# Decoder on eight cores: the instruction order of all four engines within a step, the lags between them and the PSUM banks are changed

### Which function is being tuned?

```python
def attn_layer(x, Wqkv, qs, ksc, Wo):            # 16 heads of 64, window 32
    q, k, v = split(x @ Wqkv)
    q, k = l2norm(q) * qs, l2norm(k) * ksc
    q = q * cos * scale + rotate_half(q) * sin * scale
    k = k * cos / scale + rotate_half(k) * sin / scale
    out = local_attention(q, k, v)               # softmax over own and previous window
    return out @ Wo

def ffn_layer(x, g, bln, W1, b1, W2, b2):
    xn = (x - mu) / sqrt(var + 1e-5) * g + bln
    a, gate = split(xn @ W1 + b1)
    return a * gelu(gate) @ W2 + b2

# every layer, on tokens whose second half is shifted by one:
x = x + attn_layer(shift_tokens(x), ...)
x = x + ffn_layer(shift_tokens(x), ...)
```

### What was edited?

No instruction of the compute is added or removed. The bodies of the four engines name the same blocks in another order, and some blocks move over a step's edge: ScalarE runs the second half of its softmax work one step later in its body, TensorE projects `(t + 1, 1, 0)` at the end of the step before, VectorE leaves `root(t, 5)` and the feed-forward root steps 4 and 5 to the start of its next body. The banks are dealt out anew. Cut to its core (the remaining hunks move VectorE's and ScalarE's blocks in the same manner):

```diff
@@ -982,11 +982,11 @@
 
     STEPS = DEPTH + 3
 
-    X_BANK, OUT_BANK, SHIFT_BANK, FT_BANK, GATE_BANK, VALUE_BANK, FOUT_BANK = 3, 6, 7, 3, 3, 4, 4
-    IDLE_BANK = 1
+    X_BANK, OUT_BANK, SHIFT_BANK, FT_BANK, GATE_BANK, VALUE_BANK, FOUT_BANK = 3, 2, 1, 3, 5, 4, 6
+    IDLE_BANK = 5
     PROJ_BANK = ((6, 2, 0), (7, 1, 5))
-    QK_BANK = ((0, 3), (3, 2))
-    SCORE_BANK, PROB_BANK, ATT_BANK = (4, 4), (0, 0), (2, 0)
+    QK_BANK = ((0, 3), (2, 6))
+    SCORE_BANK, PROB_BANK, ATT_BANK = (4, 4), (3, 0), (2, 0)
 
     def W(t, name):
         n = t // WTILES % 2
@@ -1257,100 +1257,108 @@
             if on(step - 2):
                 t = WTILES * (step - 2)
                 ffn_gate(t + 2)
+            if on(step - 1):
+                t = WTILES * (step - 1)
+                transpose_q(t, 0)
+            if on(step - 2):
+                t = WTILES * (step - 2)
                 ffn_value(t + 2)
             if on(step - 1):
                 t = WTILES * (step - 1)
-                project(t + 1, 1, 0)
-                transpose_q(t, 0)
+                transpose_k(t, 0)
                 project(t + 1, 1, 2)
-                transpose_k(t, 0)
             if on(step - 2):
                 t = WTILES * (step - 2)
                 ffn_out(t + 2)
             if on(step - 1):
                 t = WTILES * (step - 1)
+                transpose_q(t, 1)
+                scores(t, 0)
+                transpose_x(t + 2)
+                transpose_k(t, 1)
                 project(t + 1, 0, 2)
-                transpose_x(t + 2)
-                scores(t, 0)
+                project(t + 2, 0, 1)
+                scores(t, 1)
                 project(t + 2, 0, 0)
-                transpose_q(t, 1)
-                transpose_k(t, 1)
+                project(t + 2, 1, 0)
                 project(t + 2, 0, 2)
-                scores(t, 1)
-                transpose_k(t + 1, 0)
-                project(t + 2, 0, 1)
                 project(t + 2, 1, 1)
+                transpose_prob(t, 0)
                 transpose_q(t + 1, 0)
                 project(t + 2, 1, 2)
-                project(t + 2, 1, 0)
-                transpose_prob(t, 0)
+                transpose_q(t + 1, 1)
+                transpose_k(t + 1, 0)
+                transpose_k(t + 1, 1)
+                transpose_prob(t, 1)
                 scores(t + 1, 0)
                 attend(t, 0)
-                transpose_prob(t, 1)
+                attend(t, 1)
                 out_proj(t, 0)
-                transpose_q(t + 1, 1)
-                transpose_k(t + 1, 1)
-                attend(t, 1)
+                out_proj(t, 1)
                 scores(t + 1, 1)
+                transpose_k(t + 2, 0)
                 transpose_q(t + 2, 0)
-                transpose_k(t + 2, 0)
-                out_proj(t, 1)
                 transpose_k(t + 2, 1)
-                transpose_prob(t + 1, 0)
                 ffn_shift(t)
                 scores(t + 2, 0)
-                attend(t + 1, 0)
+                transpose_prob(t + 1, 0)
                 transpose_q(t + 2, 1)
                 transpose_prob(t + 1, 1)
                 scores(t + 2, 1)
+                attend(t + 1, 0)
+                attend(t + 1, 1)
                 ffn_transpose(t)
-                attend(t + 1, 1)
+                out_proj(t + 1, 0)
                 ffn_gate(t)
-                out_proj(t + 1, 0)
                 out_proj(t + 1, 1)
                 ffn_value(t)
                 transpose_prob(t + 2, 0)
...
@@ -1451,28 +1459,59 @@
             ffn_normT(t - 1)
 
         def body(step):
+            if on(step - 1):
+                t = WTILES * (step - 1)
+                store_q(t + 1, 0)
+                store_values(t + 2, 1)
+                store_q(t + 1, 1)
+                store_k(t + 1, 0)
+                store_k(t + 1, 1)
+                store_prob(t, 1)
+                store_att(t, 0)
+                store_att(t, 1)
+                exponentials(t + 1, 0)
+                store_k(t + 2, 0)
+                store_q(t + 2, 0)
+                exponentials(t + 1, 1)
+                store_k(t + 2, 1)
+                store_q(t + 2, 1)
+                store_prob(t + 1, 0)
+                store_prob(t + 1, 1)
+                exponentials(t + 2, 0)
+                store_att(t + 1, 0)
+                exponentials(t + 2, 1)
+                ffn_normT(t)
+                store_att(t + 1, 1)
+                store_gate(t)
+                store_prob(t + 2, 0)
+                store_prob(t + 2, 1)
             if on(step):
                 t = WTILES * step
                 shift_x(t)
             if on(step - 1):
                 t = WTILES * (step - 1)
...
                 squares(t, 0, 0)
-                squares(t, 1, 0)
+                squares(t, 0, 1)
+            if on(step - 1):
+                t = WTILES * (step - 1)
+                closing(t + 2)
+                ffn_normT(t + 1)
+            if on(step):
+                t = WTILES * step
                 squares(t, 1, 1)
             if on(step - 1):
                 t = WTILES * (step - 1)
-                ffn_normT(t + 1)
-                store_att(t + 2, 0)
                 store_att(t + 2, 1)
                 store_gate(t + 1)
             if on(step):
                 t = WTILES * step
-                squares(t, 0, 1)
+                squares(t, 1, 0)
                 shift_x(t + 1)
+                store_values(t, 0)
+                store_values(t, 1)
                 squares(t + 1, 0, 1)
                 squares(t + 1, 0, 0)
             if on(step - 1):
@@ -1480,53 +1519,28 @@
...
@@ -1565,32 +1579,32 @@
                 normalise_prob(t + 2, 1)
             if on(step):
                 t = WTILES * step
+                rotate(t, 1, 1)
                 rotate(t, 0, 0)
-                rotate(t, 1, 1)
+                rotate(t, 0, 1)
+                normalise(t, 0, 0)
                 rotate(t, 1, 0)
-                rotate(t, 0, 1)
                 normalise(t, 0, 1)
+                normalise(t, 1, 0)
                 normalise(t, 1, 1)
-                normalise(t, 0, 0)
                 rotate(t + 1, 0, 1)
                 rotate(t + 1, 0, 0)
-                normalise(t, 1, 0)
+                rotate(t + 1, 1, 0)
                 normalise(t + 1, 0, 0)
+                normalise(t + 1, 0, 1)
                 rotate(t + 1, 1, 1)
-                normalise(t + 1, 0, 1)
+                normalise_prob(t, 0)
+                normalise(t + 1, 1, 0)
                 normalise(t + 1, 1, 1)
...
@@ -1836,15 +1855,16 @@
                 cos_part(t + 2, 0, 1)
                 sin_part(t + 2, 0, 1)
                 prob_sum(t, 1)
+                cos_part(t + 2, 0, 0)
+                prob_inverse(t, 1)
+                square_sum(t + 2, 1, 0)
+                sin_part(t + 2, 0, 0)
+                square_sum(t + 2, 1, 1)
                 square_sum(t + 2, 0, 1)
-                prob_inverse(t, 1)
+                square_sum(t + 2, 0, 0)
                 cos_part(t + 2, 1, 1)
+                root(t + 2, 0)
                 sin_part(t + 2, 1, 1)
-                square_sum(t + 2, 1, 1)
-                score_max(t + 1, 0)
-                square_sum(t + 2, 0, 0)
...
+                add_ffn(t)
                 ffn_root(t + 1, 2)
-                add_ffn(t)
                 ffn_root(t + 1, 3)
                 ffn_root(t + 1, 4)
                 ffn_root(t + 1, 5)
                 ffn_root(t + 1, 6)
                 ffn_root(t + 1, 7)
                 ffn_norm(t + 1)
+            if on(step - 1):
+                t = WTILES * (step - 1)
+                square_sum(t, 0, 0)
+                cos_part(t, 0, 0)
+            if on(step - 2):
...
```

More of the change, by code:

```diff
@@ L1313, in body @@
                 ffn_shift(t + 1)
+                transpose_prob(t + 2, 1)
                 ffn_out(t)
-                transpose_prob(t + 2, 1)
-                closing(t + 2)
             if on(step):
@@ L1330, in body @@
                 ffn_transpose(t + 1)
-                attend(t + 2, 1)
-                ffn_gate(t + 1)
             if on(step):
@@ L1337, in body @@
                 t = WTILES * (step - 1)
-                ffn_value(t + 1)
+                attend(t + 2, 1)
+            if on(step):
+                t = WTILES * step
+                project(t, 1, 1)
+            if on(step - 1):
+                t = WTILES * (step - 1)
+                ffn_gate(t + 1)
+                ffn_value(t + 1)
+            if on(step):
+                t = WTILES * step
+                project(t, 1, 0)
+            if on(step - 1):
+                t = WTILES * (step - 1)
                 out_proj(t + 2, 0)
@@ L1341, in body @@
                 ffn_out(t + 1)
+                ffn_shift(t + 2)
             if on(step):
@@ L1344, in body @@
                 project(t, 0, 2)
[L1345 to L1349, removed]
                 transpose_x(t + 1)
@@ L1353, in body @@
                 project(t + 1, 0, 0)
+                project(t + 1, 1, 0)
             if on(step - 1):
```

(107 more changed lines are left out.)

6 lines of the change are left out of this document (removed).

### Where does the old version spend its time?

One profiled execution on the slowest core, in us unless ns is written; L12 is line 12 of the kernel. 1 busy time (PEld: TensorE's weight loads), 2 busy tenths in 40 slices (PEclk: granted clock), 3 DMA queues, 4 the chain that ended last, 5 costly groups with the idle time before them and its releaser, 6 DMA issues.

```text
span 385.4 us, 13345 instructions; the slowest of 8 cores (380.0 to 385.4 us)
## 1 busy us (share of the span) xinstructions
PE 359.1 (93%) x5187; PEld 262.3 (68%) x5187; DVE 314.6 (82%) x945; ACT 246.3 (64%) x496; POOL 224.8 (58%) x213
## 2 busy tenths in 40 slices
PE   7999997999999999999999978999998999999984
PEld 3756654688756887666887544887666887568883
DVE  3469899986899976999878978667999769998753
ACT  3546646677468687478675655676478675686841
POOL 4348658872568851589724765722788625698400
PEclk9999999999999999999999998999999999999999
DMA  6990012200038200077000391000175000121000
GB/s 151 280 337 31 3 40 58 58 3 2 2 100 257 74 4 2 0 231 200 3 2 3 84 292 55 3 3 2 29 236 167 3 3 1 43 84 31 3 9 14
DMA packets 8789, 27.96 MB, mean 73 GB/s; under 512 B 1355, under 2 KB 2456, under 8 KB 7192
## 3 DMA queue, kind: packets, MB, share of 16 engines
q1 hardware_dynamic: 8640, 27.07, 23.5%
q10 hardware_dynamic: 88, 0.04, 0.1%
HBM read 18.26 MB, written 0.20 MB: 48 GB/s over the span
## 4 chain that ended last, share of the span: by engine, by line
PE 52%; ACT 12%; issue 10%; DVE 10%; ACTq 0%; DVEq 0%
PE banks L1081 17%; PE banks L1160 8%; PE banks L1098 6%; PE banks L1128 5%; PE banks L1174 4%; PE banks L1202 4%; PE banks L1229 3%; DVE prob L1678 2%; ACT L1441 2%; ACT pbd L1418 2%; ACT pbd L1417 2%; DVE f_h L1748 2%; PE banks L1116 2%; ACT attT L1426 1%; ACT f_h L1441 1%
## 5 line engine op out<-in xcount | busy, mean ns | idle before, releaser
L1545 POOL TENSOR_TENSOR qk_c<-qk_c,qk_s 128x512 f32<-128x512 f32 x72 | 91.1, 1275 | 52.2 <-DVE qk_s L1630 51.8
L1081 PE MATMUL banks<-w_qkv,x_shift 128*128 128x512 f32 x216 | 107.6, 608 | 0.1
L1554 POOL TENSOR_TENSOR qk_c<-qk_c,nrm 128x512 f32<-128x512 f32 x72 | 73.9, 1044 | 36.0 <-DVE nrm L171 35.6
L1383 ACT ACTIVATE sq<-banks 128x512 f32<-128x512 f32 x72 | 43.3, 601 | 30.0 <-PE banks L1081 30.0
L1618 DVE TENSOR_TENSOR qk_c<-banks,rot 128x512 f32<-128x512 f32 x72 | 48.7, 676 | 11.5 <-ACT sq L1383 11.5
L1559 POOL TENSOR_TENSOR prob<-prob,pinv 128x512 f32<-128x512 f32 x36 | 37.3, 1043 | 34.3 <-DVE pinv L1689 33.9
L1081 PEld LDWEIGHTS banks<-w_qkv,x_shift 128*128 128x128 f32 x216 | 35.7, 194 | 21.0 <-issue 20.1
L1630 DVE TENSOR_TENSOR qk_s<-banks,rot 128x512 f32<-128x512 f32 x72 | 47.9, 678 | 0.0
L1639 DVE TENSOR_REDUCE ssq<-sq 128x8 f32<-128x512 f32 x72 | 47.1, 674 | 0.0
L1098 PEld LDWEIGHTS banks<-const,qk_c 128*128 128x128 f32 x288 | 33.2, 142 | 14.9 <-issue 13.4
L1160 PE MATMUL banks<-pbd,v_back 128*64 128x64 f32 x576 | 37.6, 227 | 6.1 <-ACT pbd L1418 4.3
(11 more groups left out here) (165 smaller groups left out, 657.9 us busy)
## 6 DMA issues: line engine op xcount, KB each, us to landing
w_qkv<-in_weights SPq DMA_DIRECT2D x6, 1536.0 KB, 10.4
v_back<-v_own SPq DMA_DIRECT2D x36, 192.0 KB, 2.5
weights<-in_weights SPq DMA_DIRECT2D x6, 1049.0 KB, 8.0
v_back<-v_own SPq DMA_DIRECT2D x24, 64.0 KB, 2.8
front_packed<-in_front_weights SPq DMA_DIRECT2D x1, 487.0 KB, 7.1
front_only<-in_front_consts SPq DMA_DIRECT2D x1, 384.0 KB, 12.1
front_x<-in_x SPq DMA_DIRECT2D x1, 256.0 KB, 3.6
front_only<-in_front_consts SPq DMA_DIRECT2D x1, 256.0 KB, 15.6
```

What stands on the lines that cost most here:

```text
L1081: pe.matmul(bank[b][:, :], x_shift[:, tok], w_qkv[:, t // WTILES % 2, cols], start=True, stop=True).then_inc(projected[kind][h], 1)
L1383: act.activation(sq[:, h, kind, :], bank[PROJ_BANK[h][kind]][:, :], ACT.Square).then_inc(squared[kind][h], 1)
L1545: pool.tensor_tensor(x, x, qk_s[:, kind, cols], ALU.add).then_inc(rotated[kind][h], 1)
L1554: pool.tensor_tensor(x, x, bcast(nrm[:, t % 2, h, HH * kind:HH * kind + HH], 2, DH), ALU.mult).then_inc(normed[kind][h], 1)
```

### How long did it take before?

| what | value |
|---|---|
| time, median of 3 runs | 387.92 us (386.77 to 388.07) |
| the profiled execution, slowest core | span 385.4 us (eight cores: 380.0 to 385.4) |
| TensorE matmuls busy | 359.1 us, 93% |
| VectorE busy | 314.6 us, 82% |
| ScalarE busy | 246.3 us, 64% |
| GpSimd busy | 224.8 us, 58% |
| chain that ended last | PE 52%, ACT 12%, issue 10%, DVE 10% |

### What was expected?

TensorE was taken to bound the layers. Per layer, 1.3 us added against 0.85 us removed, half the net about 0.2 us, gave 387.9 + 1.1 = 389.0 us, with a range of 382.0 to 395.0 us.

### Did it help?

Slower: a run takes 3.5% more time than it did.

The changed kernel took 400.95 us (median of 4, 400.27 to 401.66) against 388.0 us for the kernel before (4 runs beside it): a ratio of 1.0348, 95% interval 1.0326 to 1.037. That is 13 us slower, outside the predicted range.

The account below looks back on a forecast made before the run.

Parts of the forecast that it names:

- an order can give at most 8 to 9 us: Six layers: TensorE is busy 54.53 of 56 us per stretch, so reordering can gain about 1.5 us per stretch.
- also nearly full: VectorE, busy 49.77 of 56 us, was named as a reason that a late reciprocal can show up on TensorE.
- The 0.35 us waits for pbd: TensorE's waits for ACT's pbd copies before the first two attend blocks, 4.3 us in 13, should mostly go.
- the short ones for attT: Six short TensorE waits for attT, 1.1 us together, should mostly go.
- New waits of 0.4 us at an attend block: At attend(t + 1, 0), TensorE waits about 0.4 us for ACT's store_q and two pbd copies, ready after 2.35 us.
- 0.5 us more for f_h: Before ffn_out, less TensorE work after gate adds about 0.5 us to the 0.3 us a layer wait.
- Up to 0.4 us at the layer's turn: The layer's first projection may wait another 0.4 us because shift_x stands behind both store_prob pairs.
- A late reciprocal: First prob transpose comes about 1.4 us sooner after its scores, so lateness can show on TensorE; no size given.
- Half of the net: Per layer, 1.3 us added against 0.85 us removed; half the difference, about 0.2 us, was taken.
- The other side: Engines running ahead absorb new waits, the 0.85 us per layer gain is kept: 383 us; chance of faster 0.38.

### Why was the prediction wrong?

The kernel became 13 us slower (388.0 to 400.95 us). **The main cause is that VectorE's small root steps were held by GpSimd's long instructions.** The changed VectorE order puts sine parts between or right ahead of the root steps of a tile. A sine part releases a 128x512 addition on GpSimd, which takes 1.27 us, and a root step that begins beside it ends only when it ends. The first four steps of 18 tiles took 36.9 us where they took 14.5. With these steps cut to one column in the changed kernel, in the same order and on the same banks, they were not held, and the kernel took 393.5 us: 7.4 of the 13 us came back. The same cut in the kernel before changed nothing (ratio 1.0003). The cut also leaves out the norms of all but the first two tiles, and it let some of the hold through to the fifth root step (434 ns where it had taken 187).

The whole time understates the holds. In the stretches in which TensorE has no gap, that is, no idle time for which the profile shows no releaser, a layer took 53.1 to 53.4 us before, 55.9 us after and 52.9 us with the short steps. Over the first layer, four such layers and the end the change added some 14 us, and with the short steps all of it was gone.

The Trainium skill's page "SBUF — State Buffer", section "Who interferes with whom", says that a tensor_scalar can enter a two-port mode in which it contends with GpSimd for a shared pair of ports, that a VectorE instruction with both inputs in SBUF contends with a GpSimd instruction that reads SBUF, and that whoever issues first has the pair for its whole instruction while the other is blocked. By that rule, the trace agrees: the held ones are tensor_scalar on 128x32 (569 and 549 ns) and tensor_tensor with both inputs in SBUF (548 and 383 ns), and the sums, maxima and PSUM-fed products, 128x512, kept 0.67 to 0.69 us.

Point by point:

- *TensorE bounds the layers, the same matmuls stay, and an order can give at most 8 to 9 us.* True of what it can give. It left out what an order can take: the durations of the other engines' instructions were read as fixed, and VectorE's being "also nearly full" was given no price. This is the step that failed. VectorE was busy 49.77 of 56 us, and 22.4 us of held steps over 18 tiles put it on the chain of waits (39% of the span, from 10%).
- *The 0.35 us waits for pbd and the short ones for attT go.* They went: neither is left in TensorE's list of waits (4.3 and 1.1 us before).
- *New waits of 0.4 us at an attend block and 0.5 us more for f_h.* Neither came. The first rested on 2.35 us for ScalarE's copy of q and two copies of pbd, but three copies of 0.59 us make 1.77 us, less than the 1.98 us of TensorE's blocks ahead; the trace has such three copies in 1.65 us. The wait for f_h shrank from 2.9 us in seven to one of 1.3 us near the end. Why was not traced further.
- *Up to 0.4 us at the layer's turn, behind shift_x.* There was a wait of 0.47 us per turn (2.4 us in 5), but one block earlier, for VectorE's addition to the stream.
- *A late reciprocal can show up at the first transpose of the probabilities.* It did, 3.3 us in 11 waits for GpSimd's products. It was given no price, and the larger wait, 10.1 us for score_sub at the shared score banks, was not seen at all. With the four root steps not held it fell to 1.4 us (1.6 us before the change), so it came from the holds and not from sharing the bank.
- *Half of the net, 0.2 us a layer, so 389.0 us in a range of 382 to 395.* The direction was right, but not for its reasons. A layer without gaps lost 2.7 us (55.9 - 53.2), none of it in the waits that were counted at the attend block and for f_h. The range was made from waits of TensorE alone and had no room for a term on another engine.
- *The other side: the new waits are absorbed and the kernel is faster, near 383 us.* The order itself comes close to that. With short steps a layer took 52.9 us, and with the second load of a layer's weights issued one tile earlier as well the cores at full clock ended at 379.3 to 383.1 us.

The 5.3 us that the short steps left (393.5 against 388.2 us) are gaps, and they are no second cause of the 13 us. Beyond the stretches without gaps a core took 3 to 8 us in the kernel before, 1 to 8 us in the changed one and 8 to 17 us in the changed one with short steps. So the gaps cost more only when the holds were gone; why is not shown. The longest of the changed kernel is 4.3 us; it follows a stretch in which the DMA engines move 216 GB/s and has one packet of an instruction queue in it. The load of the next layer's other weights is issued 14.6 us behind the projections' load, not 7.8, and so falls into the attend and score blocks. With it issued one tile earlier the gaps of the kernel with short steps, added up by core, fell from 7.5 to 13.0 us to 3.2 to 5.8 us, on cores at a clock near 0.92. That TensorE lacked instructions because their fetch stood behind this load is inferred from this; how much of the whole time it costs stays open, since cores at a granted clock of 0.92 covered it in those runs.

The Trainium skill's page "Runtime: NRT & Kernel Launch", section "Instruction fetch mechanics", says that an engine's sequencer fetches its instructions in blocks through a DMA queue of its own and that this is mostly hidden. The packet in the gap fits the first part; if the gap is that fetch, which is not shown, a gap of 4.3 us is a case that was not hidden, and there the measurement decides.

### What carries over to other kernels?

A small instruction that works from SBUF to SBUF on VectorE can have two prices (here 0.19 us alone and up to 1.28 us beside GpSimd): before an order is changed, look at what GpSimd will be doing when each small step comes, and compare mean durations of the same group, not only waits. To test such a hold without touching the order, shrink the held instructions, run the same cut in the kernel before as a control, and look whether the hold has moved on to the next instruction. Compare stretches without gaps as well as whole times: the whole gave 7.4 of 13 us, the stretches all of it. Exchanging one engine's whole order in a set that was arranged together (478.8 us) says nothing about the cause.

### What did the runs show of the hardware?

- A VectorE tensor_scalar or tensor_tensor on 128x32 between SBUF tiles took 0.17 to 0.19 us with GpSimd idle and up to 1.28 us beside a 128x512 addition of GpSimd, ending within 0.06 us of the end of one. A scalar_tensor_tensor on 128x32 was held too: 0.93 us, in the places where it came first behind the shortened steps and beside GpSimd's additions.
- On 128x1 a tensor_scalar took 0.144 to 0.149 us on average in the same places and was not held. One column is no protection for a tensor_tensor with both inputs in SBUF: in the feed-forward root of the kernel with the short steps one on 128x1 took 0.69 to 0.71 us four times, where it mostly took 0.15 us, and ended within 0.02 us of GpSimd's last addition (at 108.38 and 108.36 us, for one).
- Grouping the steps does not avoid the hold while GpSimd has additions left: with the eight steps of a tile together the second took 949 ns on average.
- After the 4.3 us gap of TensorE the granted clock was 0.64 in the next 6.8 us, so part of that stretch ran at the lower of the two levels (1.2 GHz); a gap costs more than its length.
- In both kernels with the weights' load moved, some cores of every run had a mean granted clock of about 0.92 (404 us beside 393 us at 0.999 in the same run of the one), where the changed kernel's cores had 0.986 to 1.000. On one such core the clock was 1.00 up to 70 us, 0.81 from 80 to 230 us and 0.99 behind, with TensorE 98% busy from 100 to 200 us. Why was not found.
